# Expert output stage with FP32R products of parts, and three pairs gated and split in the last round of heads

## The chip, the cores and the metric

The kernel runs on the 8 cores of one Trainium2 chip, each on its own input: four batches, two cores to a batch. The metric is the time of one execution in device microseconds, that of the slowest core. Smaller is better. The five engines of a core are called PE (TensorE), DVE (VectorE), ACT (ScalarE), POOL (GpSimd) and SP (SyncE, which here issues the loads).

## The reference

Two layers, each with a mixer and a feed-forward part. The change lies in the feed-forward part of the first layer: attention with 8 heads of 64 over 1024 tokens of 128 features, whose values and outputs are each picked from 8 experts.

```python
gates = sigmoid((x @ w_gate).reshape(b, n, HEADS, EXPERTS)...)
sel = argmax(gates, axis=-1)
gm = one_hot(sel, EXPERTS) * gates
values = einsum('bhne,ehdk,bnd->bhnk', gm, value_experts, x)
attn = softmax(where(causal_mask, min, q * SCALE @ k.T))
out = einsum('bhij,bhjk->bhik', attn, values)
out = einsum('bhne,ehkd,bhnk->bhnd', gm, output_experts, out)
return out.sum(axis=1)
```

So each head's output of a token is scaled by the token's gate for that head and sent through the output matrix of one expert, and all heads are added. Everything is FP32.

## The kernel before

Features lie on the partitions and the 1024 tokens (T) along the free dimension. Heads are taken in four pairs, two heads of 64 making 128 partitions; a pair is a round, `r` or `p` from 0 to 3 (`att_rounds`, L1392). The engines each run their own list of instructions in order and wait on semaphores of one another.

A round has 16 slots `u`, two for each of 8 blocks of keys (`body`, PE L1530 on; ACT, POOL and DVE have a `body` of their own). In slot `u` PE computes the scores of one head and key block (`scores`, L1470, FP32R products of parts and a bf16 mask), ACT takes the exponential (L1663) into one of four buffers `Pq`, POOL adds it to the sum `acc` (`add`, L1743), and in odd slots PE multiplies the values with the exponentials (`weighted`, L1518). Between them stand the items of a plan written out by hand (`SLOTS`, L1172 on): projections, maxima of the scores and the value products of the experts for the next round, and, with a minus behind the name, some value products of this round. Such a value product `Vch` of token block c and head h is three FP32R products on PE, a gated multiplication of eight experts on DVE (L1818, which empties the PSUM bank) and a sum over the experts, for even c on DVE (L1782), for odd c on POOL (L1714 to L1718).

In the last round (r = 3) there is no next round to prepare, so only the value products with a minus are left: V60, V21, V20, V30, V40 in slots 1 to 4 and V61 in slot 7. There DVE does the additions of the odd slots (`add`, L1844 and L1847), so that POOL and DVE share them.

PSUM has eight banks of 128x512. Banks 0 and 1 collect the weighted values, 2 to 5 the scores, 6 and 7 (late in a round also 2 and 4) the items of the plan. `bank_turns` (L1252) walks the plan once and gives each item the bank that has been free longest, and with it the step which empties that bank; `bank_free` (L1427) waits for that step on PE.

After slot 15 ACT copies the pair's result to `O[:, r]` (L1672), PE adds up the rows of `acc` (`tail`, L1530), ACT forms the reciprocal (L1643, L1648) and DVE normalises `O[:, r]` (L1827). For rounds 0 to 2 this is done in the first slots of the next round, for round 3 after it.

Then comes the output stage. Its order is `OUT_STEPS` (L1384): for each pair r a gate step (e = -1) and eight expert steps, 36 in all. In a gate step PE spreads the pair's gates over the partitions (L1560, FP32 with 8 rows), DVE multiplies `O[:, r]` with them in place (L1866). In an expert step PE spreads the 0 or 1 of that expert (L1562, bf16 with 64 rows) into one of two pairs of banks, DVE multiplies `O[:, r]` with it into `masked` (L1866), and PE multiplies that with the expert's output matrix `wo_e` in FP32 (L1573), adding all 32 up in banks 0 and 1. A 128x1024 operand is two products of 512 columns, and an FP32 product shows as two records. PE runs one step ahead: it issues the row products of step n and then the expert product of step n-1. Last, DVE adds the result to `xT` (L1754).

`product_of_parts` (L640) is the form in which other stages have their FP32 products: each operand is split into a rounded part `hi` and the rest `lo`, both of type FP32R, and three products are added, hi with hi, hi with lo, lo with hi. Splitting takes an ACT copy into FP32R (as `round_weights`, L1585) and a POOL subtraction (as `rest_of_weights`, L1596 and L1598).

SP issues the output weights of the pairs (`outputs_sp`, L1147): those of r = 0 and 1 at once, those of 2 and 3 once the last expert product of pair r-2 is done. The loads for the next layer's attention (`att_sp`) follow on the same queue. Weights of the next attention are split after the stage by ACT and POOL.

## Time and profile before

| | |
|---|---|
| median of 3 runs | 1366.38 us (1364.88 to 1375.52) |
| the profiled execution | 1368.31 us |
| its span, first to last instruction of the slowest core | 1366.8 us |
| spans of the eight cores | 1361.7 to 1366.8 us |
| mean granted TensorE clock of the cores | 0.925 to 0.930 |

The rows further down are from the slowest core of the profiled execution. Times in a row count from the start of the span. A line of the timeline gives the start, the length, engine and line of kernel.py, operation, output<-inputs, shape, and how many instructions of that kind follow one another; in brackets stands how long the engine had been idle and which instruction ended that. The length of a PE record reaches beyond the start of the next one, since products are pipelined: what one costs is read from start to start. "Granted clock" is the share of full TensorE clock, 1.00 for 2.4 GHz and 0.50 for 1.2 GHz.

### The profile page before, as it was taken

Reading aid. Unit: us, or ns where it says so; the run is one execution under the profiler, and the core shown is the slowest. Engines: PE = TensorE matmul, PEld = TensorE weight load, DVE = VectorE, ACT = ScalarE, POOL = GpSimd, SP = SyncE. Lnnn points to the kernel's source line nnn. Section 1 sums busy time; section 2 is a strip of 40 time slices with the busy share of each in tenths; the row PEclk is TensorE's granted clock in tenths of the full one; section 3 lists DMA queues with packets and bytes.
Section 4 is the critical chain, followed back from the end, with each engine's and each line's share of the span. In section 5 each row is a group of like instructions: output and inputs, shape, how many; then the busy total and the mean of one; then the engine's idle time right before and its main releaser. Section 6 shows DMA issues by size and latency. Waiting matters only on the chain.

```text
span 1366.8 us, 20986 instructions; the slowest of 8 cores (1361.7 to 1366.8 us)
## 1 busy us (share of the span) xinstructions
PE 1165.7 (85%) x6008; PEld 664.2 (49%) x6008; DVE 906.1 (66%) x1346; ACT 662.8 (48%) x889; POOL 597.8 (44%) x493
## 2 busy tenths in 40 slices
PE   5769999989998647989989977999999996798767
PEld 2546767666666434555543334555555542122123
DVE  3878888888785368878864446667677634677222
ACT  3446666665655332355330024666666633276623
POOL 7746565655553234866830002666666660000000
PEclk9779999999999768999999998999999998599969
DMA  5000000000000100000000000000000020000000
GB/s 170 14 1 3 3 3 3 3 3 4 3 3 2 39 1 1 21 27 25 1 1 16 28 15 6 7 7 7 7 7 1 1 76 0 1 1 1 1 0 8
DMA packets 8747, 17.80 MB, mean 13 GB/s; under 512 B 3200, under 2 KB 5120, under 8 KB 8096
## 3 DMA queue, kind: packets, MB, share of 16 engines
q1 hardware_dynamic: 8640, 16.47, 3.9%
q8 instruction: 55, 0.90, 0.3%
q14 instruction: 52, 0.43, 0.1%
HBM read 15.81 MB, written 0.66 MB: 12 GB/s over the span
## 4 chain that ended last, share of the span: by engine, by line
PE 56%; DVE 17%; ACT 14%; issue 11%; POOL 1%; DVEq 1%; ACTq 0%; POOLq 0%
PE PS L1518 6%; PE PS L1573 5%; PE PS L1464 4%; PE PS L1485 4%; PE PS L1486 3%; DVE arena L1808 2%; PE PS L2046 2%; PE PS L2068 2%; PE PS L643 2%; PE PS L2032 2%; PE PS L1530 2%; DVE arena L2181 2%; PE PS L722 2%; PE PS L645 2%; PE PS L644 2%
## 5 line engine op out<-in xcount | busy, mean ns | idle before, releaser
L1743 POOL TENSOR_TENSOR arena<-arena 128x896 f32<-128x896 f32 (+6 forms) x154 | 201.1, 1321 | 60.9 <-ACT arena L1663 60.2
L1663 ACT ACTIVATE arena<-PS 128x1024 f32<-128x1024 f32 (+3 forms) x192 | 124.5, 650 | 196.6 <-PE PS L1489 97.3
L1808 DVE TENSOR_REDUCE arena<-PS 128x1 f32<-128x512 f32 (+3 forms) x288 | 150.6, 552 | 71.9 <-PE PS L1467 40.7
L1485 PE MATMUL PS<-QA,KA 128*128 128x512 f32 (+3 forms) x288 | 118.7, 413 | 2.7 <-DVE QB L1776 2.5
L1518 PE MATMUL PS<-arena 128*64 128x512 f32 (+3 forms) x576 | 114.0, 502 | 0.5 <-issue 0.3
L1464 PE MATMUL PS<-KA,QA 128*128 128x512 f32 (+3 forms) x288 | 101.8, 403 | 9.9 <-ACT QA L1634 7.1
L1739 POOL TENSOR_TENSOR arena<-arena,one_col 128x1024 f32<-128x1024 f32 x22 | 41.3, 1893 | 151.2 <-ACT arena L1663 88.3
L2181 DVE TENSOR_REDUCE arena<-PS 128x1 f32<-128x512 f32 x128 | 82.5, 686 | 27.5 <-PE PS L2046 26.7
L1486 PE MATMUL PS<-QB,KB 72*128 72x512 f32 (+3 forms) x288 | 100.7, 351 | 0.0
L1464 PEld LDWEIGHTS PS<-KA,QA 128*128 128x128 f32 x288 | 54.4, 198 | 56.9 <-issue 52.8
L1074 DVE TENSOR_TENSOR arena<-PS,arena 128x512 f32<-128x512 f32 x64 | 44.1, 689 | 55.1 <-PE PS L722 42.4
L1995 POOL TENSOR_TENSOR arena<-arena 128x512 f32<-128x512 f32 x4 | 5.1, 1274 | 172.2 <-ACT arena L2117 172.2
L2136 ACT ACTIVATE arena<-PS 128x1024 f32<-128x1024 f32 x64 | 64.4, 1023 | 26.8 <-PE PS L2057 26.6
L722 PE MATMUL PS<-arena 128*128 128x256 f32 x256 | 70.8, 399 | 7.2 <-ACT arena L907 4.2
L1866 DVE TENSOR_TENSOR arena<-arena,PS 128x1024 f32<-128x1024 f32 x36 | 43.6, 1220 | 46.6 <-PE PS L1562 38.7
L897 ACT ACTIVATE arena<-PS 128x512 f32<-128x512 f32 x64 | 38.1, 595 | 71.6 <-PE PS L710 58.0
L1485 PEld LDWEIGHTS PS<-QA,KA 128*128 128x128 f32 x288 | 57.5, 200 | 25.1 <-issue 23.1
L1573 PE MATMUL PS<-arena 128*128 128x512 f32 x128 | 66.1, 642 | 4.2 <-DVE arena L1866 4.2
L2046 PE MATMUL PS<-arena,scan_w 64*128 64x512 bf16 x128 | 47.9, 433 | 17.4 <-DVE arena L2181 17.2
L1086 DVE SCALAR_TENSOR_TENSOR arena<-arena,PS 64x64 f32<-64x64 f32 x192 | 53.8, 280 | 11.9 <-DVE arena L1086 0.5
L555 POOL TENSOR_TENSOR arena<-arena 128x1024 f32<-128x1024 f32 x16 | 38.0, 2373 | 52.7 <-DVE arena L1053 52.7
L1486 PEld LDWEIGHTS PS<-QB,KB 72*128 72x128 f32 x288 | 55.8, 194 | 2.3
(347 smaller groups left out, 2828.2 us busy)
## 6 DMA issues: line engine op xcount, KB each, us to landing
scan_w<-in_proj SPq DMA_DIRECT2D x3, 1024.0 KB, 13.7
arena<-in_moe_v SPq DMA_DIRECT2D x4, 512.0 KB, 4.7
arena<-in_moe_out SPq DMA_DIRECT2D x4, 512.0 KB, 4.6
scan_w<-in_ffn_experts SPq DMA_DIRECT2D x1, 2048.0 KB, 11.2
scan_w<-in_scan_out SPq DMA_DIRECT2D x1, 1024.0 KB, 18.7
arena<-in_att_qk SPq DMA_DIRECT2D x8, 128.0 KB, 2.1
arena<-in_mod SPq DMA_DIRECT2D x1, 768.0 KB, 7.5
xT<-in_x SPq DMA_DIRECT2D x1, 512.0 KB, 4.3
```

What stands on the lines that cost most here:

```text
L722: last = mm(bank(5)[:, 2 * P * k:2 * P * k + 2 * P], Bro[par][:, P * c:P * c + P], Cblk[:, c].rearrange("n h t -> n (h t)"), start=True, s ...
L1464: last = mm(B[:, 0:k1 - k0], QA[:, par, h, P * i:P * i + P], KA[:, par, h, k0:k1], start=True, stop=not diag, skip_group_check=True)
L1485: mm(o, KA[:, par, h, P * j:P * j + P], QA[:, par, h, q0:q1], start=True, stop=False, skip_group_check=True)
L1486: last = mm(o, KB[0:KR, par, h, P * j:P * j + P], QB[0:KR, par, h, q0:q1], start=False, stop=not diag, skip_group_check=True)
L1518: last = mm(bank(i)[64 * h:64 * h + 64, q0 - HALF * i:q1 - HALF * i], V1[:, par, j, h, :], Pq[:, j % 2, h, q0:q1], start=(j == 0), stop=(j ...
L1573: last = mm(bank(i), wo_e[:, r % 2, e, :], v2(masked[:, e % 2, :])[i], start=(n == 2), stop=(n == NOUT), skip_group_check=True)
L1663: act.activation(Pq[:, j % 2, h, P * j:T], bank(2 + 2 * h, 2)[:, P * j:T], ACT.Exp).then_inc(*S.s_act.step(f"e{u}"))
L1743: pool.tensor_tensor(acc[:, h, P * j:T], acc[:, h, P * j:T], Pq[:, j % 2, h, P * j:T], ALU.add).then_inc(*S.s_pool.step(f"a{u}", r))
L1808: dve.tensor_reduce(dst, B[:, 0:n], AX.X, ALU.max).then_inc(*S.m_dve.step(name, r))
L2046: mm(bank(6 + h), Qs[g][a][row, P * i:P * i + P], v2(Ks[g][a])[f][row], start=True, stop=True, tile_position=(64 * h, 0)).then_inc(*fm_pe. ...
L2136: act.activation(P4[:, k % 2, 2 * a:2 * a + 2].rearrange("p a t -> p (a t)"), bank(2 + 2 * a, 2), ACT.Exp).then_inc(*fa_act.step(f"e{u}"))
L2181: dve.tensor_reduce(mhalf[:, 2 * a + h, f, i:i + 1], bank(6 + h), AX.X, ALU.max).then_inc(*fm_dve.step(f"x{a}{n}{h}"))
```

## The change

- The expert products become products of parts. `O[:, r]` is split into `o_hi[r]` (ACT copy to FP32R) and the rest, which stays in `O[:, r]` (POOL subtraction, `rest_of_heads`); the output weights are split into `wo_hi` (ACT, `output_weights`) and `wo_lo` (POOL, `rest_of_output_weights`). DVE forms `m_hi` = `o_hi` times the row of 0 and 1, and `m_lo` is the rest times the same row. PE does six products of 512 columns for an expert: `wo_hi` and `wo_lo` with `m_hi`, then, after a wait for the small part, `wo_hi` with `m_lo`.
- `m_lo` is formed by POOL for experts 0, 1, 3, 4 and 6 of a pair (`LO_POOL`), for which ACT first copies the row from PSUM to SBUF (`hots`), and by DVE for experts 2, 5 and 7. In the POOL case DVE waits for ACT's copy before it reads the same banks.
- The gate steps of pairs 0, 1 and 2 go from the stage into the last round of heads: PE's row products at the end of slots 4, 6 and 8 in banks 6 and 7 (`gate_rows`), DVE's multiplication in slots 5, 7 and 9 behind the addition of the slot, ACT's copy to `o_hi` in slots 6, 8 and 10 behind the exponential, POOL's subtraction in slots 7, 9 and 11. The weights of pairs 0 and 1 are split in slots 12 and 14 on ACT, 13 and 15 on POOL. Value product V61, before in bank 7 behind V30, is now in bank 6 behind the second gate multiplication. The gate step of pair 3 stands behind the fourth expert of pair 1.
- The row products of the stage have three pairs of banks for two, and PE runs two steps ahead for one.
- `bank_handed_on`, before only in round 0, is called in every round and waits for the last user of the bank in the round before.

The diff, cut to its core:

```diff
+        wo_lo = nc.alloc_sbuf_tensor_at("wo_lo", [P, 2, NE, P], F32R, offset=arena_at + 4 * wo_e_at)[:]
+        wo_hi, m_lo01 = (nc.alloc_sbuf_tensor_at(n, s, F32R, offset=at_KA + 4 * o)[:]
+                         for n, s, o in (("wo_hi", [P, 2, NE, P], 0), ("m_lo01", [P, 2, T], 2 * T)))
+        at_QB = weights_at + 4 * 4 * T
+        hots01, hots2 = (nc.alloc_sbuf_tensor_at(n, [P, m, T], F32, offset=at + 4 * 2 * T)[:]
+                         for n, m, at in (("hots01", 2, at_QA), ("hots2", 1, at_QB)))
+        hots = [hots01[:, 0], hots01[:, 1], hots2[:, 0]]
+        o_hi01, o_hi23 = (nc.alloc_sbuf_tensor_at(n, [P, 2, T], F32R, offset=at)[:] for n, at in (("o_hi01", at_QA), ("o_hi23", at_QB)))
+        o_hi = [o_hi01[:, 0], o_hi01[:, 1], o_hi23[:, 0], o_hi23[:, 1]]
+        m_hi = nc.alloc_sbuf_tensor_at("m_hi", [P, 3, T], F32R, offset=at_Pq)[:]
+        m_lo2 = nc.alloc_sbuf_tensor_at("m_lo2", [P, T], F32R, offset=at_Pq + 4 * 3 * T)[:]
+        m_lo = [m_lo01[:, 0], m_lo01[:, 1], m_lo2]
...
+                    if moe and p == 3 and u in (4, 6, 8):
+                        for at in (6, 7):
+                            take(("rows", at, u // 2 - 2, None), p, (at,))
+                            left[at, p] = f"W{u // 2 - 2}", 0
+                            holder[at] = f"W{u // 2 - 2}", p, 0
...
-        OUT_STEPS = [(r, e) for r in range(mo.n) for e in range(-1, NE)]
-        NOUT = len(OUT_STEPS)
-        mf_pe = steps("mf_pe", sum([[f"g{n}"] * (n < NOUT) + [f"o{n - 1}"] * (n > 0 and OUT_STEPS[n - 1][1] >= 0)
-                                    for n in range(NOUT + 1)], []))
-        mf_dve = steps("mf_dve", [f"w{n}" for n in range(NOUT)] + ["x0", "x1"])
+        SCALED = (0, 1, 2)
+        OUT_STEPS = [(r, e) for r in range(mo.n) for e in range(NE)]
+        OUT_STEPS.insert(12, (3, -1))
+        NOUT, LAG = len(OUT_STEPS), 2
+        EXPERTS = [n for n, (_, e) in enumerate(OUT_STEPS) if e >= 0]
+        LO_POOL = [n for n in EXPERTS if OUT_STEPS[n][1] not in (2, 5, 7)]
+
+        def out_step(r, e):
+
+            return OUT_STEPS.index((r, e))
+
+        mf_pe = steps("mf_pe", [f"G{r}" for r in SCALED] +
+                      sum([[f"g{n}"] * (n < NOUT) + [f"o{n - LAG}"] * (n - LAG in EXPERTS) for n in range(NOUT + LAG)], []))
+        mf_dve = steps("mf_dve", [f"W{r}" for r in SCALED] + sum([[f"w{n}"] + [f"l{n}"] * (n in EXPERTS and n not in LO_POOL)
+                                                                 for n in range(NOUT)], []) + ["x0", "x1"])
+        mf_act = steps("mf_act", [f"h{r}" for r in SCALED] + sum([["h3"] * (e < 0) + [f"c{n}"] * (n in LO_POOL)
+                                                                 for n, (r, e) in enumerate(OUT_STEPS)], []))
+        mf_pool = steps("mf_pool", [f"q{r}" for r in SCALED] + sum([["q3"] * (e < 0) + [f"l{n}"] * (n in LO_POOL)
+                                                                   for n, (r, e) in enumerate(OUT_STEPS)], []))
+        wo_act, wo_pool = steps("wo_act", ["hi"]), steps("wo_pool", ["lo"])
+
+        def small_part(n):
+
+            return (mf_pool if n in LO_POOL else mf_dve).upto(f"l{n}")
...
+                elif name and name[0] == "W":
+                    pe.wait_ge(*mf_dve.upto(name))
...
-                    if r == 0:
-                        for at in (2 + 2 * h, 3 + 2 * h):
-                            bank_handed_on(at)
+                    for at in (2 + 2 * h, 3 + 2 * h):
+                        bank_handed_on(at, r - 1)
...
+            def bank_handed_on(at, p):
+
+                if (at, p) in LEFT[moe]:
+                    name, r = LEFT[moe][at, p]
+                    pe.wait_ge(*(S.m_act if name in ("V0", "V1") else S.m_dve).upto(name, r))
...
+                    if moe and p == 3 and u in (4, 6, 8):
+                        gate_rows(u // 2 - 2)
...
+            def gate_rows(r):
+
+                if r == 0:
+                    pe.wait_ge(*gt_pool.upto("best"))
+                    pe.wait_ge(*gt_act.upto("best"))
+                for i in range(2):
+                    bank_free("rows", 6 + i, r)
+                    last = mm(bank(6 + i), gwide[:, r], v2(gT)[i], start=True, stop=True)
+                last.then_inc(*mf_pe.step(f"G{r}"))
...
-                for n in range(NOUT + 1):
+                for n in range(NOUT + LAG):
                     if n < NOUT:
                         r, e = OUT_STEPS[n]
-                        if n >= 2:
-                            pe.wait_ge(*mf_dve.upto(f"w{n - 2}"))
+                        if n == 2:
+                            pe.wait_ge(*mf_dve.upto("W2"))
+                        if n >= 3:
+                            pe.wait_ge(*mf_dve.upto(f"w{n - 3}"))
+                            if n - 3 in LO_POOL:
+                                pe.wait_ge(*mf_act.upto(f"c{n - 3}"))
+                            elif n - 3 in EXPERTS:
+                                pe.wait_ge(*mf_dve.upto(f"l{n - 3}"))
                         for i, t in enumerate((slice(0, HALF), slice(HALF, T))):
-                            o = bank(2 + 2 * (n % 2) + i)
+                            o = bank(2 + 2 * (n % 3) + i)
                             if e < 0:
                                 last = mm(o, gwide[:, r], gT[:, t], start=True, stop=True)
                             else:
                                 last = mm(o, wide[:, r, e], hotT[:, t], start=True, stop=True)
                         last.then_inc(*mf_pe.step(f"g{n}"))
-                    if n > 0 and OUT_STEPS[n - 1][1] >= 0:
-                        r, e = OUT_STEPS[n - 1]
+                    n -= LAG
+                    if n in EXPERTS:
+                        r, e = OUT_STEPS[n]
                         if e == 0:
-                            pe.wait_ge(wo_dma[r % 2], (r // 2 + 1) * 16)
-                        if n == 2:
+                            pe.wait_ge(*wo_pool.upto("lo", r))
+                        if n == EXPERTS[0]:
                             pe.wait_ge(*S.s_act.upto("o", 3))
                             pe.wait_ge(*S.t_act.upto("ln", 3))
-                        pe.wait_ge(*mf_dve.upto(f"w{n - 1}"))
+                        turn = EXPERTS.index(n) % 3
+                        pe.wait_ge(*mf_dve.upto(f"w{n}"))
+                        for w in (wo_hi, wo_lo):
+                            for i in range(2):
+                                mm(bank(i), w[:, r % 2, e, :], v2(m_hi[:, turn])[i], start=(n == EXPERTS[0] and w is wo_hi), stop=False,
+                                   skip_group_check=True)
+                        pe.wait_ge(*small_part(n))
                         for i in range(2):
-                            last = mm(bank(i), wo_e[:, r % 2, e, :], v2(masked[:, e % 2, :])[i], start=(n == 2), stop=(n == NOUT),
+                            last = mm(bank(i), wo_hi[:, r % 2, e, :], v2(m_lo[turn])[i], start=False, stop=(n == EXPERTS[-1]),
                                       skip_group_check=True)
-                        last.then_inc(*mf_pe.step(f"o{n - 1}"))
+                        last.then_inc(*mf_pe.step(f"o{n}"))
...
+        def output_weights(act, r):
+
+            act.wait_ge(wo_dma[r % 2], (r // 2 + 1) * 16)
+            act.activation(wo_hi[:, r % 2], wo_e[:, r % 2], ACT.Copy).then_inc(*wo_act.step("hi"))
+
+        def rest_of_output_weights(pool, r):
+
+            pool.wait_ge(*wo_act.upto("hi", r))
+            pool.tensor_tensor(wo_lo[:, r % 2], wo_e[:, r % 2], wo_hi[:, r % 2].bitcast(F32), ALU.subtract
+                               ).then_inc(*wo_pool.step("lo"))
+
+        def rest_of_heads(pool, r):
+
+            pool.wait_ge(*mf_act.upto(f"h{r}"))
+            pool.tensor_tensor(O[:, r], O[:, r], o_hi[r].bitcast(F32), ALU.subtract).then_inc(*mf_pool.step(f"q{r}"))
...
+                    if moe and p == 3 and u in (6, 8, 10):
+                        act.wait_ge(*mf_dve.upto(f"W{u // 2 - 3}"))
+                        act.activation(o_hi[u // 2 - 3], O[:, u // 2 - 3], ACT.Copy).then_inc(*mf_act.step(f"h{u // 2 - 3}"))
+                    if moe and p == 3 and u in (12, 14):
+                        act.wait_ge(*S.s_pe.upto("s15", 2))
+                        output_weights(act, u // 14)
...
+                for n, (r, e) in enumerate(OUT_STEPS):
+                    if e < 0:
+                        act.wait_ge(*mf_dve.upto(f"w{n}"))
+                        act.activation(o_hi[r], O[:, r], ACT.Copy).then_inc(*mf_act.step(f"h{r}"))
+                    elif n in LO_POOL:
+                        at_n = LO_POOL.index(n)
+                        act.wait_ge(*mf_pe.upto(f"g{n}"))
+                        if at_n >= 3:
+                            act.wait_ge(*mf_pool.upto(f"l{LO_POOL[at_n - 3]}"))
+                        act.activation(hots[at_n % 3], bank(2 + 2 * (n % 3), 2), ACT.Copy).then_inc(*mf_act.step(f"c{n}"))
+                    if e == 4 and 1 <= r < 3:
+                        output_weights(act, r + 1)
...
+                    if moe and p == 3 and u in (7, 9, 11):
+                        rest_of_heads(pool, (u - 7) // 2)
+                    if moe and p == 3 and u in (13, 15):
+                        rest_of_output_weights(pool, u // 15)
...
+                for n, (r, e) in enumerate(OUT_STEPS):
+                    if e < 0:
+                        rest_of_heads(pool, r)
+                    elif n in LO_POOL:
+                        at_n, turn = LO_POOL.index(n), EXPERTS.index(n)
+                        if turn >= 3:
+                            pool.wait_ge(*mf_pe.upto(f"o{EXPERTS[turn - 3]}"))
+                        pool.wait_ge(*mf_act.upto(f"c{n}"))
+                        if e == 0:
+                            pool.wait_ge(*mf_pool.upto(f"q{r}"))
+                        pool.tensor_tensor(m_lo[turn % 3], O[:, r], hots[at_n % 3], ALU.mult).then_inc(*mf_pool.step(f"l{n}"))
+                    if e == 4 and 1 <= r < 3:
+                        rest_of_output_weights(pool, r + 1)
...
+                    if moe and p == 3 and u in (5, 7, 9):
+                        n = (u - 5) // 2
+                        dve.wait_ge(*mf_pe.upto(f"G{n}"))
+                        dve.wait_ge(*S.t_dve.upto("n", n))
+                        dve.tensor_tensor(O[:, n], O[:, n], bank(6, 2), ALU.mult).then_inc(*mf_dve.step(f"W{n}"))
...
-                    o = O[:, bass.ts(r, 1)].rearrange("k a t -> k (a t)")
+                    hot = bank(2 + 2 * (n % 3), 2)
                     dve.wait_ge(*mf_pe.upto(f"g{n}"))
                     if e < 0:
                         dve.wait_ge(*S.t_dve.upto("n", r))
+                        dve.tensor_tensor(O[:, r], O[:, r], hot, ALU.mult).then_inc(*mf_dve.step(f"w{n}"))
+                        continue
+                    turn = EXPERTS.index(n)
                     if e == 0:
-                        dve.wait_ge(*mf_dve.upto(f"w{n - 1}"))
-                    if e >= 0 and n >= 3:
-                        before = n - 2 if e >= 2 else n - 3
-                        if OUT_STEPS[before][1] >= 0:
-                            dve.wait_ge(*mf_pe.upto(f"o{before}"))
-                    dve.tensor_tensor(o if e < 0 else masked[:, e % 2, :], o, bank(2 + 2 * (n % 2), 2), ALU.mult
-                                      ).then_inc(*mf_dve.step(f"w{n}"))
-                dve.wait_ge(*mf_pe.upto(f"o{NOUT - 1}"))
+                        dve.wait_ge(*mf_act.upto(f"h{r}"))
+                    if turn >= 3:
+                        dve.wait_ge(*mf_pe.upto(f"o{EXPERTS[turn - 3]}"))
+                    if n in LO_POOL:
+                        dve.wait_ge(*mf_act.upto(f"c{n}"))
+                    dve.tensor_tensor(m_hi[:, turn % 3], o_hi[r].bitcast(F32), hot, ALU.mult).then_inc(*mf_dve.step(f"w{n}"))
+                    if n not in LO_POOL:
+                        dve.wait_ge(*mf_pool.upto(f"q{r}"))
+                        dve.tensor_tensor(m_lo[turn % 3], O[:, r], hot, ALU.mult).then_inc(*mf_dve.step(f"l{n}"))
+                dve.wait_ge(*mf_pe.upto(f"o{EXPERTS[-1]}"))
```

## Rows read from the trace of the kernel before

**Rows 1.** The page, part 1: busy time and share of the span, instructions, by engine.

```profile
PE 1165.7 (85%) x6008; PEld 664.2 (49%) x6008; DVE 906.1 (66%) x1346; ACT 662.8 (48%) x889; POOL 597.8 (44%) x493
```

**Rows 2.** Windows: stretch, length, then busy us (instructions) by engine, granted clock, DMA.

```profile
680.00:706.00 26.00, 25.14 (x129) 13.09 (x128) 20.03 (x20) 11.39 (x18) 13.61 (x11) 1.00 0.00 1
706.00:715.00 9.00, 5.39 (x16) 1.48 (x16) 3.55 (x4) 2.85 (x3) 0.00 (x0) 0.80 0.00 0
715.00:805.00 90.00, 85.88 (x200) 28.09 (x200) 41.21 (x35) 0.83 (x2) 1.41 (x2) 0.96 0.05 16
```

**Rows 3.** Groups by line of 706 to 806 us: count, busy us, mean ns, idle.

```profile
L1573 PE MATMUL PS<-arena 128*128 128x512 f32 x128 | 66.1, 642 | 4.2 <-DVE arena L1866 4.2
```

**Rows 4.** Timeline, PE in the output stage: start us, us, what.

```profile
743.68 0.60 PE L1562 MATMUL PS<-arena 64*128 64x512 bf16 x2
...
744.21 1.98 PE L1573 MATMUL PS<-arena 128*128 128x512 f32 x4
...
746.13 0.60 PE L1562 MATMUL PS<-arena 64*128 64x512 bf16 x2
```

**Rows 5.** Timeline, PE among FP32R products of an earlier round.

```profile
642.49 0.40 PE L645 MATMUL PS<-wv_hi,h_lo 128*128 128x512 f32 x1
...
642.73 0.34 PE L1485 MATMUL PS<-QA,KA 128*128 128x384 f32 x1
...
643.09 0.23 PE L1489 MATMUL PS<-mask_kq,identb 128*128 128x128 bf16 x1
...
643.44 0.39 PE L1486 MATMUL PS<-QB,KB 72*128 72x512 f32 x1
```

**Rows 6.** Timeline, PE in the last round and the output stage.

```profile
690.75 0.28 PE L1485 MATMUL PS<-QA,KA 128*128 128x256 f32 x1
...
694.96 0.40 PE L643 MATMUL PS<-wv_hi,h_hi 128*128 128x512 f32 x1
...
697.19 0.50 PE L1485 MATMUL PS<-QA,KA 128*128 128x512 f32 x1
...
706.91 1.94 PE L1530 MATMUL PS<-arena,ones_f 128*64 128x512 f32 x8 [1.26 <-ACT arena L1672]
...
708.78 1.98 PE L1560 MATMUL PS<-arena 8*128 8x512 f32 x4
...
715.17 1.19 PE L1573 MATMUL PS<-arena 128*128 128x512 f32 x1 [0.31 <-DVE arena L1866]
...
739.34 1.96 PE L1573 MATMUL PS<-arena 128*128 128x512 f32 x4 [1.18 <-DVE arena L1866]
...
762.31 3.40 PE L1573 MATMUL PS<-arena 128*128 128x512 f32 x4 [1.53 <-DVE arena L1866]
...
801.24 3.70 PE L1573 MATMUL PS<-arena 128*128 128x512 f32 x8
```

**Rows 7.** Timeline, DVE from the last round to the stage's start.

```profile
692.47 0.69 DVE L1818 TENSOR_TENSOR arena<-PS,arena 128x512 f32<-128x512 f32 x1
...
696.21 1.83 DVE L1847 TENSOR_TENSOR arena<-arena 128x640 f32<-128x640 f32 x1 [0.26 <-ACT arena L1663]
...
712.49 3.69 DVE L1866 TENSOR_TENSOR arena<-arena,PS 128x1024 f32<-128x1024 f32 x3
```

**Rows 8.** Timeline, ACT in the last round: exponentials of slots 5, then 6 and 7.

```profile
691.94 0.81 ACT L1663 ACTIVATE arena<-PS 128x768 f32<-128x768 f32 x1 [1.16 <-PE PS L1486]
694.56 1.47 ACT L1663 ACTIVATE arena<-PS 128x640 f32<-128x640 f32 x2 [1.81 <-PE PS L1486]
```

**Rows 9.** Timeline, POOL: a weight split, a sum and an addition of the last round.

```profile
627.77 2.37 POOL L1598 TENSOR_TENSOR wv_lo<-arena,wv_hi 128x1024 fp32r<-128x1024 f32 x1
...
691.45 1.43 POOL L1716 TENSOR_TENSOR arena<-arena 128x128 f32<-128x128 f32 x1
...
695.47 1.88 POOL L1743 TENSOR_TENSOR arena<-arena 128x640 f32<-128x640 f32 x1 [0.34 <-ACT arena L1663]
```

**Rows 10.** The page, part 6: loads, KB each, us from issue to landing.

```profile
arena<-in_moe_out SPq DMA_DIRECT2D x4, 512.0 KB, 4.6
```

24 lines of the change are left out of this document (9 added, 15 removed).

## The prediction

> **What bounds the kernel now.** I read the page first: TensorE (PE) is busy 85% of the span [rows 1], so its time counts wherever it isn't waiting. Then the windows by stage. In the expert output stage (715 to 805 us) PE is busy 85.9 of 90.0 us and VectorE (DVE) 41.2, while ScalarE (ACT) and GpSimd (POOL) stand nearly idle; in the last round of heads (680 to 706) PE is busy 25.1 of 26.0 us and DVE 20.0, ACT 11.4, POOL 13.6 [rows 2]. So the stage is PE's, and the work that the change adds there falls on engines with room; the round that receives the moved work is PE's too, but DVE is close behind, in order and with waits both ways.
>
> The groups by line say what PE does in the stage: 128 records of the FP32 expert product, 66.1 us [rows 3]. The timeline of one step gives the period: row product pair at 743.68, expert products 744.21, next pair at 746.13. That is 0.53 us for the two bf16 row products and 1.92 for the two FP32 products, 2.45 us an expert [rows 4].
>
> **Expert products as parts.** An FP32R product of 128x512 occupies PE for 0.23 to 0.24 us, its weight load hidden (642.49, and the next product at 642.73) [rows 5]. I take 0.23. An expert now has three products on two halves: 6 x 0.23 = 1.38 us for 1.92. Going from a bf16 to an FP32R operand isn't free: the second FP32R product starts 0.35 us after a 128-column bf16 one (643.09 to 643.44) [rows 5], where 0.23 and a quarter of 0.21 (0.05) account for 0.28; I add 0.07. A step is 0.53 + 1.38 + 0.07 = 1.98 us.
>
> From the first expert product on, PE has 32 products of 1.45 (46.4), 29 row pairs of 0.53 (15.4; three are issued ahead) and one gate pair of 1.9 (four FP32 records at 708.78, 1.98 with the overlap) [rows 6]: 63.7 us.
>
> *DVE* does 11 multiplications for 8 experts (one each, and the small part of three) at 1.23 [rows 7]: 11 x 1.23 / 8 = 1.69 us a step, below 1.98. *ACT* has five copies of 1024 columns an eight, 1.1 us each by the 0.81 of 768 columns [rows 8]. *POOL* is nearer: a two-operand 128x1024 operation took 2.37 us [rows 9]. Five to eight experts is 1.5 us a step, but pairs 1 and 2, or 4 and 5, of an eight come at 2.4 against 1.98, and in r=1 the split of pair 3 (q3) and of a weight block, in r=2 another block, stand ahead of a small part. A small part has to be there about 5.3 us after its row pair starts (two more row pairs, one product, four of the next six); row pair, copy and POOL take 0.55 + 1.1 + 2.5 = 4.2, slack 1.1. Two extras of 2.4 with 2 steps between give stalls of 1.6 and 0.9 in r=1; with 0.6 at the start that is 3.1 us. Bounds: 0, and 7 if every extra POOL operation (three of 2.4) shows in full.
>
> *Clock.* The stage before ran at 0.96 of full clock, and its start at 0.80 [rows 2]: after a wait of 1.53 us four product records took 3.40 us where they else take 1.98 [rows 6]. One such spell stays, at the start: 2 us (bounds 0 and 4).
>
> So the stage takes 63.7 + 3.1 + 2 = 68.8 us from its first product to its last, against 89.8 before (715.17 to 801.24 + 3.70 = 804.94) [rows 6]: 21.0 less. The first product also no longer waits behind the gate multiplication of pair 0. After the normalisation DVE did gate, expert, expert from 712.49 (1.23 each) [rows 7]; now the first of them is an expert's. 1.3 less.
>
> **Loads.** The output weights of r=2 and 3 (4.6 us to landing [rows 10]) now start when the last expert of r-2 is done and must be there at ACT's split, about three steps (5.9 us) later; SP's queue holds only the attention loads behind them, needed 25 us on. POOL's and ACT's splits of the attention weights come after the loop, still 20 us before their use. Nothing. The bank waits added to the rounds from the second on fall behind PE's own wait for the maxima that close a round: nothing; without that cover one DVE operation, 0.7 us.
>
> **The last round of heads**, where I expect most of it back. Gate pairs are FP32 with 8 rows, yet cost 1.9 us each: 5.7 us of PE issue. But PE waits in order, and what it waits for is DVE, so I follow times. S5 is the score product of slot 5, e5 its exponential, V61 a value product, W0 to W2 the gate multiplications.
> 1. Gate rows 0 come right behind product V40, in the same bank 6; DVE evicts V40 at 692.47 to 693.16 [rows 7], since it is behind. PE, which went on to S5 at 690.75 [rows 6], now waits until 693.3, issues 1.9, and starts S5 at 695.3: +4.6.
> 2. e5 ended 692.75 [rows 8], now 697.4; DVE adds (0.9, by length from 1.23 for 1024) and does W0 (1.23), to 699.7. Gate rows 1 need those banks and stand ahead of S7: 699.8 to 701.7. Before, S7 started some 0.8 ahead of V61's 694.96 [rows 6], so it is 7.6 late.
> 3. V61 takes bank 6, held until W1; W1 is behind the add of slot 7, that behind e7, that behind S7 just issued. From S7 to e7's end it was 694.1 to 696.03 [rows 8], 1.9; now 701.7 to 703.6, add to 704.9, W1 to 706.2. The add of slot 7 took 1.83 us for 640 elements while POOL's of the same size ran (695.47, 1.88) [rows 7, 9]; where it doesn't meet POOL 0.8, but POOL's new split of pair 0 (2.4 us) is in its way. From V61 to S8 it was 2.2 us (694.96 to 697.19) [rows 6]; S8 is at 708.6: +11.4.
> 4. Gate rows 2 behind S8: +1.9, 13.3.
> 5. S9 is at 711.1, e9 ends at 712.7, DVE's add waits for POOL's split of pair 1 and ends at 714.6, W2 at 715.9. ACT's split of pair 2 waits for it and keeps e11 back by 2.2; the splits of output weights (1.1 each) stand before e13 and e15 and cost 0.9: 16.4.
> 6. POOL gets five operations of 2.4 us beside its 13.6 of the round. At the end its queue holds q2, an add, a weight split and the last add; sum of rows some 0.5 later: 16.9.
>
> The row sum starts at 723.8 for 706.91 [rows 6]. Bounds: 5.7 (issue alone) and 22 (steps 3 and 5 each a POOL operation longer). PE stands still for about 2, 1, 4 and 2 us there; a clock drop as above at one or two of these: 2.5 us (0 to 10, the latter if all its work of the round runs at half clock, less what the waits hide).
>
> The Trainium skill, "SBUF — State Buffer", section "SBUF: two separate sides", says that GpSimd and a VectorE operation with two SBUF inputs exclude each other for whole instructions; by it the add of step 3 waits for the end of POOL's split, as I took it (1363.5 in the sum below); without it the row sum would come some 1 us sooner, 1362.5. The trace agrees: 1.83 us for the add that met POOL's. The same rule leaves a VectorE operation with one PSUM input free.
>
> **Sum.** -21.0 - 1.3 + 16.9 + 2.5 = -2.9 us. The profiled execution took 1368.3 us (span 1366.8 and 1.5 around it), 1.9 above the median of 1366.4; so 1365.4 for an execution like it, 1363.5 against the median.
>
> **Rivals.**
> *A: the last round pays issue alone*, 5.7 us, because DVE's backlog is gone by the time (bank order, or e7 and W1 quicker than worked out). -21.0 - 1.3 + 5.7 = -16.6: 1349.8. For it: PE's 25.1 of 26 us, DVE has 6 us free. Against: V40's eviction time, and V61 tied to W1. 0.17.
> *B: the clock.* With four holes in the round PE stays at half speed through it: 10 for 2.5, +4.6: 1371, slower but within 1%. For it: the 3.40 us after a hole of 1.53. Against: a hole of 1.18 us before 739.34 was followed by the usual 1.96 [rows 6]. 0.15. The Trainium skill, "TensorE: Matmul & The Clock Gate", Part 1, has it that an idle PE falls back to 1.2 GHz and earns 2.4 by steady work; this case's 3.40 us agrees, and by it B would be more likely than I put it.
> *C: slower, POOL and DVE take turns in the stage.* If DVE's multiplication (one input in PSUM) also shuts POOL out, each of 23 POOL operations is 2.4 + 1.2 long, 83 us for the stage instead of 68.8: +14.2 - 2.9 = +11.3, 1377.7. It decides from the point where POOL's operation exceeds 8 x 1.98 / 5 = 3.2 us. Against: DVE's eviction at 692.47, with one input in PSUM, took its 0.69 us although POOL's operation of 691.45 lasted to 692.88 [rows 7, 9]. 0.06.
> *D: FP32R doesn't help*, the weight load not hidden with six different operands: 0.3 a product, +13: 1377. Against [rows 5]. 0.02.
>
> **Numbers.** Forecast (range 1356 to 1369) 0.60, A 0.17, B 0.15, C 0.06, D 0.02. Likeliest 1363.5. To hold eight in ten I go from A to C: 1349 to 1377. Over 1% (13.7 us, about what a measurement of this kernel can tell from no change) faster: A, 0.17; slower: half of C and D and the far end of B, 0.06; within: 0.77.
>
> **What would show it.** Expert step 1.98 us on PE, stage 69 us; last round (680 to the row sum) 44 instead of 27 us, with PE waiting about 2.3 us for V40's eviction at the first gate pair and 3.8 for W1 at V61; POOL 2.4 us in the stage, DVE 1.23; PE waiting for POOL at the small parts of r=1. I am wrong if V61 doesn't wait, if the clock in the round is clearly below 0.9, or if POOL's operations are over 3 us.

## Result, and the profile after

The changed kernel took 1377.95 us (median) against 1369.12 us for the kernel before on the same chip. The ratio is **1.0047, 95% interval 1.0029 to 1.0066**: about 6.4 us slower, inside the 1% band, but on the other side of the forecast of 2.9 us faster. The medians are over all executions, the ratio, here and below, over those alone in which neither half of the chip showed a lower clock and a longer time than usual. The profiled execution took 1371.45 us, its slowest core (core 5) 1369.9.

Three pieces hold all that the change touches: the last round of heads (from one row sum to the next), the way from the row sum to the first expert product, and the output stage. On all eight cores of the two profiled executions, from PE's timelines (the output stage is counted from its first expert product to the start of its last; to the end of the last it is 0.6 us more before and 0.4 after):

| | before | after | forecast for after |
|---|---|---|---|
| last round | 26.9 to 27.0 | 49.5 to 49.6 on four cores, 52.4 on four; mean 51.0 | 26.9 + 16.9 + 2.5 = 46.3 |
| row sum to first product | 8.2 to 8.3 | 6.9 to 7.8; mean 7.3 | 7.0 |
| output stage | 88.2 to 89.2; mean 88.9 | 70.6 to 74.3; mean 72.4 | 21.0 less: 67.9 (68.8 to the end of the last product) |
| clock in round / stage | 1.00 / 0.96 to 0.97 | 0.74 to 0.76 / 0.92 to 0.98 | |
| the three together, mean | 124.1 | 130.7 | 121.2 |

The three pieces grew by 6.6 us, which agrees with the ratio's 6.4. The eight spans of these two executions differ by 3.8 us in the mean only (1364.3 and 1368.1), so the rest of the kernel was 2 to 3 us shorter in this one; why isn't shown. The stage gave back 16.5 us instead of 21.0, the round cost 24.0 instead of 19.4, and the start gave 0.9 instead of 1.3. These misses, 4.5 + 4.6 + 0.4, are the 9.5 us between forecast and measurement.

The page's part 1 after, beside [rows 1]:

```profile
PE 1162.7 (85%) x6072; PEld 677.0 (49%) x6072; DVE 921.3 (67%) x1358; ACT 690.8 (50%) x917; POOL 660.5 (48%) x521
```

PE's busy time fell by 3.0 us only, though the expert products alone should have given back 32 x (1.92 - 1.36) = 18: a record at half clock is twice as long and still counts as busy. The windows of core 5 (columns as in [rows 2]) show where:

```profile
677.00:690.00 13.00, 10.73 (x47) 5.56 (x46) 10.57 (x11) 5.54 (x6) 6.12 (x4) 1.00 0.00 0
690.00:700.00 10.00, 9.70 (x24) 3.72 (x25) 3.29 (x4) 1.47 (x3) 2.08 (x2) 0.66 0.01 2
700.00:710.00 10.00, 6.42 (x19) 2.57 (x17) 4.07 (x4) 1.70 (x3) 3.85 (x2) 0.57 0.00 0
710.00:720.00 10.00, 10.00 (x31) 3.82 (x30) 2.69 (x3) 4.07 (x6) 5.31 (x4) 0.67 0.00 1
720.00:727.00 7.00, 4.66 (x26) 2.69 (x28) 4.92 (x3) 4.02 (x7) 7.00 (x5) 0.87 0.00 0
733.00:807.00 74.00, 71.78 (x250) 39.55 (x251) 51.81 (x45) 21.94 (x23) 54.84 (x25) 0.91 0.06 20
```

Up to 690 the round runs at full clock. From there to its end the granted clock is 0.66, 0.57, 0.67 and 0.87; before the change it was 1.00 for the whole round. From 710 to 720 PE is busy all ten microseconds and gets two thirds of full clock.

The timeline of PE on core 5 (start us, us, what; in brackets the idle time before and who ended it), first the round, then the stage:

```profile
690.30 2.98 PE L1590 MATMUL PS<-arena 8*128 8x512 f32 x4 [2.35 <-DVE arena L1928]
...
699.07 1.98 PE L1590 MATMUL PS<-arena 8*128 8x512 f32 x4
...
701.30 0.75 PE L1524 MATMUL PS<-QA,KA 128*128 128x512 f32 x1
701.85 0.63 PE L1525 MATMUL PS<-QB,KB 72*128 72x512 f32 x1
706.06 0.76 PE L655 MATMUL PS<-wv_hi,h_hi 128*128 128x512 f32 x1 [3.58 <-DVE arena L1948]
...
711.64 1.98 PE L1590 MATMUL PS<-arena 8*128 8x512 f32 x4
713.55 0.50 PE L1524 MATMUL PS<-QA,KA 128*128 128x512 f32 x1
...
715.97 0.69 PE L1524 MATMUL PS<-QA,KA 128*128 128x384 f32 x1
...
724.85 0.44 PE L1552 MATMUL PS<-arena 128*64 128x128 f32 x4 [1.08 <-ACT arena L1738]
726.55 1.94 PE L1564 MATMUL PS<-arena,ones_f 128*64 128x512 f32 x8 [1.26 <-ACT arena L1753]
...
733.49 1.19 PE L1628 MATMUL PS<-m_hi,wo_hi 128*128 128x512 f32 x2 [3.60 <-DVE m_hi L1984]
...
766.10 1.12 PE L1632 MATMUL PS<-m_lo,wo_hi 128*128 128x512 f32 x2 [1.46 <-POOL m_lo L1855]
...
778.22 0.60 PE L1614 MATMUL PS<-arena 64*128 64x512 bf16 x2
778.75 0.72 PE L1628 MATMUL PS<-m_hi,wo_hi 128*128 128x512 f32 x2
779.31 0.62 PE L1628 MATMUL PS<-m_hi,wo_lo 128*128 128x512 f32 x2
779.76 0.61 PE L1632 MATMUL PS<-m_lo,wo_hi 128*128 128x512 f32 x2
780.31 0.60 PE L1614 MATMUL PS<-arena 64*128 64x512 bf16 x2
...
804.88 0.62 PE L1632 MATMUL PS<-m_lo,wo_hi 128*128 128x512 f32 x2
805.34 0.61 PE L1628 MATMUL PS<-m_hi,wo_hi 128*128 128x512 f32 x2
805.79 0.62 PE L1628 MATMUL PS<-m_hi,wo_lo 128*128 128x512 f32 x2
806.24 0.62 PE L1632 MATMUL PS<-m_lo,wo_hi 128*128 128x512 f32 x2
```

In the round (L1590 gate rows, L1552 value-weighted products, L655 to L657 V products) the waits stand where the forecast had them: 2.35 us for the eviction of V40 (forecast 2.3), 3.58 us ahead of V61 for W1's multiplication (3.8; on the other cores 3.6 to 4.0). Behind V61 PE waits for nobody up to 724.85. The clock does not stand where it had it. The first gate pair runs at half clock (2.98 us for 1.98), the second, 8.8 us later, at full clock; but the score product at 701.30 takes 0.75 us, where the same shape takes 0.47 to 0.50 at full clock, although PE had not been idle since 690.30. The same happens again between 713.55 and 715.97.

These windows also show what the 22.6 us of the round on this core (26.9 to 49.6) are made of. Three gate pairs are 5.7 us of issue. PE is idle for 50.0 - 41.5 = 8.5 us, against 1.8 before (26.00 - 25.14 up to 706 in [rows 2], and 0.9 of the wait ahead of the row sum behind it): 6.7 more. The clock that was not granted is 0.34 x 10 + 0.43 x 10 + 0.33 x 10 + 0.13 x 7 = 11.9 us, less 1.8 for the half of the V61 wait, in which PE had nothing to do: an estimate of 10.1 us. That makes 22.5. On core 2, a 52.4 us core, the same reckoning gives 5.7, 8.1 and 11.2 of 25.5.

In the stage a step is 778.22 to 780.31, 2.1 us (successive row pairs at 778.22, 780.31, 782.40, 784.50 are 2.09 to 2.10 apart; the earlier ones, at 739.59, 741.72 and 743.84, 2.12 to 2.13), against 1.98 in the forecast. At the end, where no row pair stands between the products, six take 804.88 to 806.24, 1.36 us: 0.23 each, as forecast.

Groups by line of 733 to 807 us (count, busy us, mean ns, idle and releaser):

```profile
L1855 POOL TENSOR_TENSOR m_lo<-arena,hots 128x1024 fp32r<-128x1024 f32 x20 | 47.6, 2391 | 20.6 <-ACT hots L1771 20.6
L1984 DVE TENSOR_TENSOR m_hi<-o_hi,PS 128x1024 fp32r<-128x1024 f32 x32 | 38.0, 1217 | 20.6 <-ACT hots L1771 19.0 <-PE PS L1614 1.6
L1632 PE MATMUL PS<-m_lo,wo_hi 128*128 128x512 f32 x62 | 20.6, 415 | 1.5 <-POOL m_lo L1855 1.5
```

POOL and DVE take 2.39 and 1.22 us an operation, as planned: they do not take turns, and PE waits for POOL once for longer than 0.3 us.

That one wait tells something more. On core 2 it is as long as on core 5 (PE's timeline, then the window of that stretch):

```profile
768.06 0.70 PE L1632 MATMUL PS<-m_lo,wo_hi 128*128 128x512 f32 x2 [1.46 <-POOL m_lo L1855]
```

```profile
760.00:775.00 15.00, 13.07 (x49) 6.74 (x48) 9.41 (x8) 5.83 (x6) 12.31 (x6) 1.00 0.01 2
```

and the window of the same stretch on core 5 is

```profile
760.00:775.00 15.00, 13.27 (x39) 6.58 (x39) 8.18 (x7) 5.21 (x6) 10.98 (x5) 0.77 0.01 2
```

The wait is the same, 1.46 us; on core 5 the clock falls to half behind it (0.77 over the window) and on core 2 it stays at 1.00. From that wait to the stage's end it is 39.9 us on core 2, where the clock held, and 42.1 on core 5 (41.0 on two more cores with a shorter spell): the price of a wait is not only its length. The four cores with a spell there take 73.3 to 74.3 us for the stage and the others 70.6 to 71.1; 1.1 us of that arose at the stage's start, where their first spell fell. The same four had the shorter rounds (49.6 for 52.4), and over the three pieces the eight cores differ by 1.5 us only.

### The profile page after: what moved, and what is told of

Same layout as the page of the kernel before. It is cut to its first block, busy times and chain, and to the rows that moved or that the text cites. A ratio compares the mean times of both kernels' runs of the same rounds, so it can differ in the third digit from the quotient of the medians.

```text
span 1369.9 us, 21396 instructions; the slowest of 8 cores (1364.9 to 1369.9 us)
## 1 busy us (share of the span) xinstructions
PE 1162.7 (85%) x6072; PEld 677.0 (49%) x6072; DVE 921.3 (67%) x1358; ACT 690.8 (50%) x917; POOL 660.5 (48%) x521
## 4 chain that ended last, share of the span: by engine, by line
PE 56%; DVE 16%; ACT 14%; issue 11%; POOL 1%; DVEq 0%; ACTq 0%; POOLq 0%
PE PS L1552 6%; PE PS L1524 4%; PE PS L1504 4%; PE PS L1525 3%; PE PS L1628 3%; DVE arena L1918 2%; PE PS L2166 2%; PE PS L655 2%; PE PS L2188 2%; PE PS L734 2%; PE PS L2152 2%; DVE arena L2301 2%; PE PS L1564 2%; PE PS L657 2%; ACT arena L919 2%
## 5 line engine op out<-in xcount | busy, mean ns | idle before, releaser
L1552 PE MATMUL PS<-arena 128*64 128x512 f32 (+3 forms) x576 | 118.3, 518 | 1.5 <-ACT arena L1738 1.1
L1504 PEld LDWEIGHTS PS<-KA,QA 128*128 128x128 f32 x288 | 54.5, 198 | 56.9 <-issue 52.6
L1086 DVE TENSOR_TENSOR arena<-PS,arena 128x512 f32<-128x512 f32 x64 | 44.0, 688 | 54.2 <-PE PS L734 41.5
L1524 PEld LDWEIGHTS PS<-QA,KA 128*128 128x128 f32 x288 | 58.4, 203 | 31.2 <-issue 29.3
L1098 DVE SCALAR_TENSOR_TENSOR arena<-arena,PS 64x64 f32<-64x64 f32 x192 | 53.8, 280 | 11.9 <-DVE arena L1098 0.5
L1855 POOL TENSOR_TENSOR m_lo<-arena,hots 128x1024 fp32r<-128x1024 f32 x20 | 47.6, 2391 | 20.6 <-ACT hots L1771 20.6
L544 POOL TENSOR_TENSOR w_lo<-scan_w,w_hi 128x128 fp32r<-128x128 f32 x16 | 22.4, 1399 | 69.6 <-ACT w_hi L857 69.6
```

Source lines behind the costliest of these rows:

```text
L1098: last = dve.scalar_tensor_tensor(Hs[n, c, n], Hs[n, c - 1, n], dec[n, c:c + 1], add, ALU.mult, ALU.add)
L1504: last = mm(B[:, 0:k1 - k0], QA[:, par, h, P * i:P * i + P], KA[:, par, h, k0:k1], start=True, stop=not diag, skip_group_check=True)
L1524: mm(o, KA[:, par, h, P * j:P * j + P], QA[:, par, h, q0:q1], start=True, stop=False, skip_group_check=True)
L1552: last = mm(bank(i)[64 * h:64 * h + 64, q0 - HALF * i:q1 - HALF * i], V1[:, par, j, h, :], Pq[:, j % 2, h, q0:q1], start=(j == 0), stop=(j ...
```

## The experiments

The theory: the round costs what its waits and issue cost, about 17 us, and the half clock behind them costs the rest; in the stage the step is longer by the switch between bf16 and FP32R operands. The rivals: that the gate pairs cost the same wherever they stand (so that the place is no matter), that one wait (V61) carries the round, or that GpSimd's new splits do.

**e1, the gates back in the stage.** The FP32R products stay, all four gate pairs go back into the list of output steps, nothing is added to the round.

```diff
-        SCALED = (0, 1, 2)
+        SCALED = ()
-        OUT_STEPS.insert(12, (3, -1))
+        OUT_STEPS.insert(20, (3, -1))
+        OUT_STEPS.insert(12, (2, -1))
+        OUT_STEPS.insert(4, (1, -1))
+        OUT_STEPS.insert(0, (0, -1))
```

> The changed kernel with all four gate steps in the output stage: pair 0's at its start, those of pairs 1, 2 and 3 behind the fourth expert of the pair before. The last round of heads keeps only the two splits of output weights. Theory (the moved gating costs more than it saves, because PE waits there for DVE and loses its clock): the round, 49.5 us from its start to the row sum in the changed kernel and 27.0 before, comes back to 28 to 29; the stage gets three gate pairs of 2.0 us and a start that is 2.3 us longer, and is some 80 us from first to last product for 89.8 before. In sum 7 to 11 us under the kernel before, ratio 0.992 to 0.995. Rival (the move is neutral and the parts are what is slow): ratio 1.003 or more, since the stage grows by what the round gives back.

Measured: ratio 0.999 [0.9949, 1.0031], where 0.992 to 0.995 had been expected. The round is 27.7 us again on every core, so 23 of its 24 us are the moved work's; 0.8 are left with the splits of output weights. But the stage took 83.2 to 88.7 us for the 80 expected, with its clock at 0.83 to 0.93, and the way to the first product 10.3 to 12.0. The three together are 124.3 us (121.3 to 128.3), as before the change. PE's timeline, core 1:

```profile
714.94 1.01 PE L1617 MATMUL PS<-arena 64*128 64x512 bf16 x2 [1.90 <-DVE arena L1979]
718.32 1.19 PE L1631 MATMUL PS<-m_hi,wo_hi 128*128 128x512 f32 x2 [2.38 <-DVE m_hi L1988]
...
758.59 1.19 PE L1635 MATMUL PS<-m_lo,wo_hi 128*128 128x512 f32 x2 [1.45 <-POOL m_lo L1859]
```

Two products take 1.19 us behind these waits, 0.70 to 0.72 at full clock. So FP32R products as such gain only what the waits of the gate steps and the clock behind them leave. Neither expectation was met: the gain did not come, and the rival (place is no matter, 1.003 or more) falls too, since the three pieces differ by 6.4 us with the place in the two profiled executions. The intervals of the two ratios just overlap.

**e2, V61 ahead of the second gate pair, and e8, the same with POOL's first split one slot later.** Both move gate pairs 1 and 2 one slot later; e8 also keeps POOL's split out of the way of DVE's add. For the gate rows and for POOL's split in e2:

```diff
-                    if moe and p == 3 and u in (4, 6, 8):
+                    if moe and p == 3 and u in (4, 7, 9):
...
-                    if moe and p == 3 and u in (7, 9, 11):
+                    if moe and p == 3 and u in (7, 10, 12):
```

The multiplications move from slots 5, 7, 9 to 5, 8, 10 and ACT's splits from 6, 8, 10 to 6, 9, 11. In e8 POOL's are in 8, 10, 12.

> The changed kernel with the second gate pair behind value product V61 (end of slot 7 for slot 6), its multiplication on DVE in slot 8 behind V61's eviction, and the third pair in slot 9; ACT and POOL follow one slot later. Theory (the wait of V61 for the second gate multiplication, 3.6 us of idle PE and the half clock behind it, is a large part of the loss): PE does not wait before V61, the round is 4 to 8 us shorter than in the changed kernel, ratio 0.999 to 1.002. Rival (only the issue of gate rows and the first wait matter, or the wait moves to the next slot): ratio stays 1.004 to 1.005.

> As the version with V61 ahead of the second gate pair, but POOL's split of pair 0 stands in slot 8 behind the addition, no longer in slot 7 ahead of DVE's addition. There the hole ahead of V61 had gone and one of 3.49 us stood ahead of the second gate pair, with DVE's addition of 640 columns at 3.02 us behind POOL's split. Theory (POOL's two-operand work and DVE's additions exclude each other, and PE waits in order behind the addition and V61's eviction): the addition is back to 0.8 us, the hole 2.2 us shorter, round 2 to 5 us shorter than in that version, round plus start plus stage near 129 for 132. Rival (additions take long for another reason, or the hole is made by the exponential): addition still near 3 us, no change.

Measured: e2 1.0069 [1.004, 1.0097], round 47.0 to 53.8 us; e8 1.006 [1.0033, 1.0087], round 45.7 to 49.7 (means 50.4 and 48.6; 51.0 in the changed kernel). e2 missed its expectation of 0.999 to 1.002. V61's wait is gone in both, and another has come in its place. In e2 on core 1, DVE's timeline, POOL's and PE's:

```profile
704.76 3.02 DVE L1963 TENSOR_TENSOR arena<-arena 128x640 f32<-128x640 f32 x1 [3.34 <-ACT arena L1738]
```

```profile
704.76 2.34 POOL L1658 TENSOR_TENSOR arena<-arena,o_hi 128x1024 f32<-128x1024 f32 x1
```

```profile
708.53 3.74 PE L1590 MATMUL PS<-arena 8*128 8x512 f32 x4 [3.49 <-DVE arena L1929]
```

On core 0 of the same execution the two start together as well, and POOL's is the one that is long (DVE's timeline and POOL's):

```profile
701.78 0.82 DVE L1963 TENSOR_TENSOR arena<-arena 128x640 f32<-128x640 f32 x1 [3.79 <-ACT arena L1738]
```

```profile
701.78 3.03 POOL L1658 TENSOR_TENSOR arena<-arena,o_hi 128x1024 f32<-128x1024 f32 x1
```

In e8 (core 1), DVE's and PE's:

```profile
704.24 0.83 DVE L1963 TENSOR_TENSOR arena<-arena 128x640 f32<-128x640 f32 x1 [3.54 <-ACT arena L1738]
```

```profile
705.81 2.09 PE L1590 MATMUL PS<-arena 8*128 8x512 f32 x4 [1.29 <-DVE arena L1929]
```

The add of 640 elements, all operands in SBUF, takes 0.83 us alone. Where POOL's split starts with it, one of the two gets longer: the add 3.02 us (2.34 for the split and 0.68 for itself) on cores 1, 5, 6 and 7, the split 3.03 us on cores 0, 2, 3 and 4. It is read as taking its turn behind the whole of the other's instruction, which is what the Trainium skill, "SBUF — State Buffer", section "SBUF: two separate sides", says; the 3.02 agrees. PE's wait ahead of the second gate pair is 3.49 us on the four cores where the add was the long one and 1.3 on the four others, and their rounds are 52.6 to 53.8 us and 47.0 to 49.1: the cores that lost the turn are some 5 us longer, more than twice the wait. In e8, where nothing meets, the wait is 1.29 to 1.30 us on every core. On core 1 the row sum's wait for POOL falls from 3.40 to 1.64 too.

The round of e8 is 2.4 us shorter than the changed kernel's, of the 24 that it costs. The way to the first product and the stage took that back (8.5 and 73.7 us for 7.3 and 72.4), and the three pieces are 130.8, for 132.2 in e2 and 130.7 in the changed kernel. e8 met neither the expected 2 to 5 us under e2's round (1.8) nor the expected 129 for the sum, though on core 1 the add and the wait fell as its theory says. V61's wait and the first split together are a tenth of what the round pays for.

**e3 and e5, PE kept busy in the two waits.** Extra products, which nobody reads, are put ahead of gate rows 0 and of V61: in e3 small ones (bf16, 64 rows), 8 and 14 of them, in e5 full ones (FP32R, 128 rows), 9 and 13. For e3:

```diff
+            def keep_busy(at, times):
+
+                for _ in range(times):
+                    mm(bank(at), wide[:, 0, 0], hotT[:, 0:HALF], start=True, stop=True, skip_group_check=True)
...
+                if r == 0:
+                    bank_free("rows", 7, r)
+                    keep_busy(7, 8)
...
+                    if moe and p == 3 and u == 7:
+                        pe.wait_ge(*S.s_act.upto("e6", r))
+                        keep_busy(2, 14)
```

In e5 the operands are `h_hi[:, 0:P], h_hi[:, 0:HALF]`.

> The changed kernel with bf16 products that nobody reads, 8 of 512 columns ahead of the first gate pair and 14 ahead of V61, in banks that are free there, so that PE is busy while it waits; every wait stays. Theory of the clock (half speed after the holes costs some 6 us of the round): granted clock in the round from 0.57 to 0.87 back to near 1.0, the round 4 to 7 us shorter, ratio 0.999 to 1.002. Rival (the round is set by the chain through ACT and DVE, and PE's speed is hidden): clock restored but ratio 1.004 to 1.006.

> As the kernel with filler products, but the fillers use all 128 rows and FP32R, as the products of the rounds do: 9 of 512 columns ahead of the first gate pair, 13 ahead of V61; nobody reads them. In the run with bf16 fillers of 64 rows PE was busy through the holes and its clock still fell to 0.57. Theory (the clock needs products that use the array in full; gate pairs with 8 rows and fillers with 64 count for little): the clock stays at 1.00 up to S7 at least, the round is 44 to 46 us for 49.5 to 52.4 in the changed kernel, ratio 0.999 to 1.002. Rival (it is the gate pairs themselves, whatever precedes them, that bring the clock down): clock in the round 0.75 to 0.83, ratio 1.003 to 1.005.

Measured: e3 1.0039 [1.0009, 1.0068], round 49.1 to 50.7 us at a clock of 0.80 to 0.83; e5 1.0002 [0.9969, 1.0036], round 45.5 to 46.5 at 0.85 to 0.89. PE in e3, core 2 and then core 3:

```profile
687.42 1.90 PE L1589 MATMUL PS<-arena 64*128 64x512 bf16 x8
689.85 2.99 PE L1601 MATMUL PS<-arena 8*128 8x512 f32 x4 [0.53 <-DVE arena L1939]
```

```profile
691.19 1.95 PE L1601 MATMUL PS<-arena 8*128 8x512 f32 x4 [0.53 <-DVE arena L1939]
```

and in e5 (core 2), and below it two windows of the same core (columns as above):

```profile
690.92 2.25 PE L1589 MATMUL PS<-h_hi 128*128 128x512 f32 x9
693.47 1.95 PE L1601 MATMUL PS<-arena 8*128 8x512 f32 x4 [0.30 <-DVE arena L1939]
...
699.88 2.63 PE L1601 MATMUL PS<-arena 8*128 8x512 f32 x4 [0.81 <-DVE arena L1959]
```

```profile
694.00:698.00 4.00, 4.00 (x17) 1.45 (x15) 0.83 (x2) 0.81 (x1) 1.27 (x1) 1.00 0.01 4
...
702.00:706.00 4.00, 4.00 (x11) 2.98 (x11) 0.70 (x1) 0.70 (x1) 2.03 (x1) 0.50 0.00 0
```

With the small fillers the wait shrank from 2.35 to 0.53 us, and the gate pair still fell into half clock on five cores of eight (2.88 to 3.05 us); on the three others it took 1.95 behind the same fillers and the same wait. With the full ones it took 1.95 on all eight. On core 2 the clock stayed at 1.00 to 698; it fell only with the second gate pair, behind a wait of 0.81.

e3 missed both its expectations: the clock did not come back to near 1.0, and the ratio lies between the two. e5 came near its own, with the ratio as expected and a round up to 0.5 us longer, but its clock did not hold up to S7. Nothing but the fillers was changed, and they add PE work rather than take any away; yet the round of e5 is 5.0 us shorter in the mean (46.0 for 51.0), and its longest (46.5) is 3.0 below the shortest of the changed kernel (49.5). Reckoned as above, half clock costs 5.1 us of it on seven cores and 6.8 on one, for 10.1 to 11.2. That is the clock, and only a part of it. The three pieces are 125.9 us, for 130.7.

**e4, the remaining gate pair of the stage six steps earlier.** It parts the gate step of pair 3 from the work of pair 1 where POOL's queue was longest.

```diff
-        OUT_STEPS.insert(12, (3, -1))
+        OUT_STEPS.insert(6, (3, -1))
```

> The changed kernel with the gate step of pair 3 behind the sixth expert of pair 0, where POOL has no split of output weights beside it, for behind the fourth of pair 1. Theory (POOL's queue of two splits makes PE wait 1.5 us at expert 4 of pair 1, and a half clock of 5 us follows): that wait and the low clock go, 3 to 4 us shorter, ratio 1.001 to 1.003. Rival (the stage is PE's issue throughout): no change, 1.004 to 1.005.

Measured: 1.0048 [1.0006, 1.009]. The stage is 71.0 to 72.4 us on every core, without the 73.3 to 74.3 of half of the cores; the round has the same two lengths (49.5 to 49.6 on seven cores, 52.4 on one). The ratio is that of its rival (1.004 to 1.005), not the 1.001 to 1.003 of its theory. The three pieces are 1.4 us shorter than the change's (129.3), which the ratio cannot show; 1.1 of it comes from the round, where fewer cores fell into the 52.4, and which this edit does not touch. On core 1 a wait of 1.45 us for POOL stands at 759.78 now, and the clock is 0.95 to 0.96 in the stage: the wait moved, it was not removed.

**e6, one gate pair in the round, three spread over the stage.** The gate rows of pair 0 stand in slot 9, where PE need not wait for DVE; those of pairs 1 to 3 come behind the second expert of the pair before; DVE takes four small parts of eight for three; in the stage the weight splits stand one step later, and pair 1's goes there from the round.

```diff
-        SCALED = (0, 1, 2)
+        SCALED = (0,)
-        OUT_STEPS.insert(12, (3, -1))
+        OUT_STEPS.insert(18, (3, -1))
+        OUT_STEPS.insert(10, (2, -1))
+        OUT_STEPS.insert(2, (1, -1))
-        LO_POOL = [n for n in EXPERTS if OUT_STEPS[n][1] not in (2, 5, 7)]
+        LO_POOL = [n for n in EXPERTS if OUT_STEPS[n][1] not in (1, 3, 5, 7)]
```

> The products of parts with the side work spread out: only pair 0's gate pair stays in the last round, at the end of slot 9 behind V61, its copy in slot 14 and POOL's split in slot 15; the gate steps of pairs 1, 2 and 3 stand behind the second expert of the pair before; POOL forms the small parts of the even experts, DVE those of the odd ones; the weights of pairs 1 to 3 are split behind the sixth expert of the pair before. Theory (PE's waits for DVE in the round and for POOL in the stage, with the low clock behind them, are what ate the gain): round 29 to 31 us, row sum to first product 7 to 8, stage 74 to 77, together 111 to 115 for 124 before, ratio 0.990 to 0.993, faster than both kernels. Rival (a stage with three gate steps in it loses its clock as the version with four did): stage 82 or more, ratio 0.998 to 1.002.

Measured: **0.9934 [0.9912, 0.9956]**, 9.0 us faster than before. The round is 29.65 us at a clock of 1.00 on six cores and 31.2 on two: with one gate pair that PE does not wait for, the round costs 2.7 us more than before, and with three 24. The stage is 76.7 to 81.5, above the 74 to 77 expected, and so are the three pieces (116.8 for 111 to 115); the ratio lies just above its 0.990 to 0.993. What is left in it (core 5):

```profile
726.61 0.71 PE L1634 MATMUL PS<-m_lo,wo_hi 128*128 128x512 f32 x2 [1.46 <-POOL m_lo L1858]
...
747.40 0.70 PE L1634 MATMUL PS<-m_lo,wo_hi 128*128 128x512 f32 x2 [1.45 <-POOL m_lo L1858]
...
769.60 1.12 PE L1634 MATMUL PS<-m_lo,wo_hi 128*128 128x512 f32 x2 [1.45 <-POOL m_lo L1858]
```

One wait of 1.45 us stands behind each gate step. Behind the first the clock held, behind the second it was 0.50 from 749.40 to 752.40, and behind the third it fell at once (1.12 us for two products). The cause, as read from the order of ACT's list and tested in e9: ACT's split of the gated pair waits for DVE's multiplication, and the copy that POOL needs is queued behind it.

**e7, row pairs and products of two experts at a time** (on e6): PE issues two row pairs, then the products of two experts, so that it changes operand types half as often.

```diff
-                for n in range(NOUT + LAG):
+                for what, n in [t for k in range(0, NOUT + LAG, 2) for t in (("g", k), ("g", k + 1), ("o", k - 2), ("o", k - 1))]:
```

> The same with row products issued for two steps at a time and then the products of two experts, so that PE changes between bf16 and FP32R once in two steps. Theory (the change costs 0.2 us of PE each time, as 2.12 us a step against 1.36 for six products and 0.53 for the row pair says): 16 changes less, 2 to 3.2 us under the ungrouped version. Rival (the 0.2 us is not the change but a wait, or the buffers run dry): no gain, or some us longer with PE waiting for DVE.

Measured: **0.9887 [0.9861, 0.9914]**; the three pieces fall from 116.8 to 111.8 us, 5 us, where 2 to 3.2 had been expected. The stage alone fell by 6.1 us and its start grew by 1.0.

**e9, ACT's split and POOL's one step later** (on e7), so that the copy for the small part goes first.

```diff
-                    if e < 0:
-                        act.wait_ge(*mf_dve.upto(f"w{n}"))
-                        act.activation(o_hi[r], O[:, r], ACT.Copy).then_inc(*mf_act.step(f"h{r}"))
-                    elif n in LO_POOL:
+                    if n in LO_POOL:
...
+                    if n - 1 in GATES:
+                        act.wait_ge(*mf_dve.upto(f"w{n - 1}"))
+                        act.activation(o_hi[r + 1], O[:, r + 1], ACT.Copy).then_inc(*mf_act.step(f"h{r + 1}"))
```

> As the version with two rows at a time, but in the stage ACT's copy and POOL's split of the next pair's gated output stand one step later, behind the copy and the small part of the next expert, so that ACT does not wait for DVE's gate multiplication with a row copy queued behind it. Theory (the 1.45 us waits for POOL's small part at the step behind each gate step, each with a possible spell of half clock, come from ACT's queue): the three waits go, stage 67 to 71 us for 73 to 76, together 106 to 109 for 112, ratio 0.984 to 0.988. Rival (POOL's two operations in a row make the wait wherever they stand): the waits move by a step, no change.

Measured: **0.9867 [0.9802, 0.9932]**, 1352.1 against 1368.2 us; the stage is 69.3 to 69.5 us on every core, the three pieces 107.4, both as expected. The interval is wide (four executions) and overlaps that of e7; the 4.4 us between them are read from the pieces. PE (core 0):

```profile
743.85 0.70 PE L1635 MATMUL PS<-m_lo,wo_hi 128*128 128x512 f32 x2 [0.21 <-POOL m_lo L1857]
...
748.54 0.70 PE L1635 MATMUL PS<-m_lo,wo_hi 128*128 128x512 f32 x2 [0.51 <-POOL m_lo L1857]
...
766.98 1.03 PE L1618 MATMUL PS<-arena 64*128 64x512 bf16 x4
767.94 0.73 PE L1631 MATMUL PS<-m_hi,wo_hi 128*128 128x512 f32 x2
...
770.89 1.03 PE L1618 MATMUL PS<-arena 64*128 64x512 bf16 x4
```

The waits of 1.45 us are 0.21 and 0.51 now. Two steps take 766.98 to 770.89, 3.91 us, against 4.24 for two of the changed kernel's steps: a change of operand type there and back costs about 0.33 us. Sixteen of them less are 5.3 us, which is the size of e7's gain. That also closes the sum of the step: 2 row products of 0.21, six products of 0.23 (1.36 together), and 0.33 make 2.12.

## Why the prediction was wrong

Its forecast was 1363.5 us, 2.9 faster; measured was about 6.4 slower, at 1372.8 by the ratio on the given median. That lies above the forecast case's 1356 to 1369 and inside the wider 1349 to 1377, and the sign was wrong. The step that failed is the clock in the round, put at 2.5 us and measured at 10.1 to 11.2. The second is the change between operand types in the stage. By its own steps:

- **Clock in the round, 2.5 us (bounds 0 to 10)**: this is the term that turned the sign. It was chosen as one or two spells like the stage's; instead the clock is at half for 24 of the 31 us from 691 to 722 on core 5, and falls again while PE is busy. The estimate of the loss is 10.1 us on core 5 and 11.2 on core 2 (the reckoning under the windows), at and over the upper bound. e5 shows that it is the clock: 5.0 us of the round came back with extra work alone, and the clock was still at 0.87.
- **The last round, steps 1 to 3**: the two waits stand where they were forecast: 2.35 us for V40's eviction, 3.58 to 4.0 for W1 ahead of V61. The add that met POOL's split took 1.22 us rather than 0.8 on core 5.
- **Steps 4 to 6** were too dear. They put 5.5 us behind V61, 1.9 of them the gate pair. On core 5 PE is idle for 2.3 us from V61 to the row sum, against 1.6 before. So the round without its clock costs 5.7 + 6.7 = 12.4 us on core 5 and 13.8 on core 2, where the forecast had 16.9. This error hid a part of the clock's: the whole round, 24.0 for 19.4, misses by 4.6 where the clock term alone misses by 8.
- **Expert products as parts**: right for the products (0.23 us), for DVE (1.22), POOL (2.39) and for PE as the engine that sets the stage. The term that was mis-sized is the 0.07 us for a bf16 to FP32R change. It was read behind a 128-column product in one direction only. The row pair's 0.53, taken from before, holds some 0.10 of the change between types already, so it counted 0.17 in all for what measures 0.33. A step is 2.09 to 2.13 us and not 1.98, which is 3.5 to 4.8 us over 32 steps: the stage's miss by its own size (e7 and e9 show the 0.33).
- **POOL's stalls** were put at 3.1 us; 1.46 and 0.20 to 0.27 were measured. **The stage's clock** was put at 2 us for one spell at the start; that spell came (on core 5 products of 1.19 and 1.05 us up to about 739), and on four cores a second behind the POOL stall. These two errors roughly cancel, which is luck.
- **The start**: 6.9 us on four cores, as worked out (7.0), 7.7 to 7.8 on the others.
- **Rival B**, PE at half speed through the round, has the mechanism that failed here and is the nearest in time (1371), and it was given 0.15. That its time comes so near is partly luck: its round is dearer than the measured one (26.9 for 24.0) and its stage cheaper by 4.5. The row weighed against it, a wait of 1.18 us that did no harm, says less than it seemed to: a wait of 1.46 us harmed core 5 and not core 2.
- **Rival A** (issue alone) falls with V61's wait; in e6 one gate pair that PE does not wait for comes near its idea, at 2.7 us with the splits beside it. **Rival C** falls with POOL's 2.39 us, **rival D** with 0.23 us a product.

The Trainium skill, "TensorE: Matmul & The Clock Gate", Part 1, says that an idle PE falls back to 1.2 GHz and earns 2.4 by steady work. The trace agrees for the first fall (2.98 us for 1.98 behind 2.35 us of waiting); it also shows falls at 701.3 and 716 with no wait just before them, and 0.67 granted in ten microseconds of busy time. The forecast itself said that by this rule rival B would be likelier than it put it, and did not follow it.

Not settled: why the clock falls again while PE is busy. On core 5 each of these falls comes within 4 us of the start of a gate pair, so the gate pairs may have a part in it; but e6's gate pair left the clock at 1.00 on six cores of eight. No run held it at 1.00 with all three gate pairs in the round, so the 10.1 to 11.2 us remain an estimate, of which e5 gave back about half.

## What to carry over

Work moved into a stretch where PE is full costs more than its issue when it makes PE wait: the round with three 1.9 us gate pairs, in places where the next bank was not free, is 24 us longer, and with one where it was free 2.7 us. Price the half clock behind each wait, not only the wait, and look whether it would be one spell or a chain of them. Where operand types alternate on PE, group the like ones: two experts at a time gave 5 us here for a change of order.

## What the runs showed of the hardware

- A busy PE can be granted less than the full clock: 0.67 over ten microseconds in which PE was busy all the time (changed kernel, core 5).
- After eight bf16 products of 64 rows and a wait of 0.53 us the gate pair ran at half clock on five cores of eight and at full clock on three (e3); after nine FP32R products of 128 rows and 0.30 to 0.35 us it ran at full clock on all eight (e5). The two runs differ in operand type, in rows, in the length of the filler and in the wait; which of these it was wasn't separated.
- The same wait of 1.46 us was followed by half clock on four of eight cores and by full clock on the others, in one execution of one program.
- Changing between bf16 and FP32R operands and back costs PE some 0.33 us, both with six products in between (a step of 2.12 us) and with twelve (3.91 us for two).
- A VectorE addition and a GpSimd split, all operands in SBUF, that start together: on four cores the addition took 3.02 us for 0.83, on the four others the split 3.03 us for 2.34 (e2).
